# Cross-attention with three single-bank score buffers and three half-unit maxima buffers in PSUM

## The edit

The two score banks become three (two again in the last group, whose output tiles take the third), and the two maxima buffers of two banks become three of one bank. Each half of a unit (512 keys) has its own bank, its own semaphore step and its own reduction; one more reduction at the end of each group joins the 16 x 2 halves into the 16 maxima, and the transpose of the maxima waits for that.

```diff
--- before.py
+++ after.py
@@ -598,6 +598,7 @@
         acc = sb("acc", [P, HPG, S])
         cT = sb("cT", [P, G + 1, S])
         rden = sb("rden", [P, S])
+        mx_parts = sb("mx_parts", [P, 2, UNITS, 2])
         mx = sb("mx", [P, 2, UNITS])
         top = sb("top", [UNITS, 2, 2, P], F32R)
         stats = sb("stats", [P, NT, 6])
@@ -608,8 +609,8 @@
         var = sb("var", [P, NT])
         rstd = sb("rstd", [P, NT])
         shift = sb("shift", [P, NT])
-        ps_s = [ctx.enter_context(nc.psum_tensor(f"c_ps_s{n}", [P, S], F32)) for n in range(2)]
-        ps_mx = [ctx.enter_context(nc.psum_tensor(f"c_ps_mx{n}", [P, S2], F32)) for n in range(2)]
+        ps_s = [ctx.enter_context(nc.psum_tensor(f"c_ps_s{n}", [P, S], F32)) for n in range(3)]
+        ps_mx = [ctx.enter_context(nc.psum_tensor(f"c_ps_mx{n}", [P, S], F32)) for n in range(3)]
         ps_pv = ctx.enter_context(nc.psum_tensor("c_ps_pv", [P, S], F32))
         ps_job = ctx.enter_context(nc.psum_tensor("c_ps_job", [P, S], F32))
 
@@ -631,6 +632,7 @@
         hi_ready = sem("hi_ready")
         mx_done = sem("mx_done")
         mx_taken = sem("mx_taken")
+        mx_joined = sem("mx_joined")
         inverted = sem("inverted")
         normalised = sem("normalised")
         stats_ready = sem("stats_ready")
@@ -657,7 +659,7 @@
             if n < len(FIRST):
                 return (ps_job, ps_pv)[n % 2][:]
             if job[0] == "out" and job[1] == B - 1:
-                return ps_mx[job[2] // 2][:, job[2] % 2 * S:(job[2] % 2 + 1) * S]
+                return (ps_mx + ps_s[2:])[job[2]][:]
             return ps_job[:]
 
         def before_in_bank(job):
@@ -678,6 +680,14 @@
 
         def pair_tile(n):
             return probs[:, n % PROB_RING]
+
+        def score_bank(n):
+
+            return ps_s[n % (3 if n < SLOTS * (GROUPS - 1) else 2)][:]
+
+        def mx_bank(i, m, c):
+
+            return ps_mx[(2 * (UNITS * i + m) + c) % 3][:]
 
         def exp_tile(n):
             return probs[:, n // 2 % PROB_RING, n % 2, :]
@@ -861,7 +871,7 @@
                     act.wait_ge(pv_done, old // 2 + 1)
                     of, kt, p = old // (2 * KVT), old // 2 % KVT, old % 2
                     act.wait_ge(summed, ADDS * of + 2 * (max(kt, 1) - 1) + p + 1)
-                nc.scalar.activation(exp_tile(n), ps_s[n % 2][:], ACT.Exp).then_inc(exp_done, 1)
+                nc.scalar.activation(exp_tile(n), score_bank(n), ACT.Exp).then_inc(exp_done, 1)
 
             def take_context(i):
                 act.wait_ge(pv_done, KVT * (i + 1))
@@ -926,7 +936,7 @@
                                              wv[:, n, :], start=n == 0, stop=n == KT - 1)
                 elif kind == "ext":
 
-                    pe.wait_ge(mx_taken, UNITS * (job[1] + 1))
+                    pe.wait_ge(mx_joined, job[1] + 1)
                     i = nc.tensor.matmul(to[0:UNITS, 0:P], mx[:, job[1] % 2, :], ident[:], start=True, stop=True)
                 elif kind == "den":
                     of = job[1]
@@ -949,7 +959,8 @@
                             pe.wait_ge(normalised, G * (b + 1))
                     else:
                         if piece == 0:
-                            pe.wait_ge(mx_taken, UNITS * GROUPS)
+                            pe.wait_ge(mx_taken, 2 * UNITS * GROUPS)
+                            pe.wait_ge(exp_done, SLOTS * (GROUPS - 1))
                         pe.wait_ge(normalised, G * b + piece + 1 + (t if piece == G - 1 else 0))
                     if b == 0 and t == 0 and piece == 0:
                         pe.wait_ge(wo_in, 16)
@@ -965,22 +976,23 @@
                     pe.wait_ge(stack_in[g], STACK_IN * (i // G + 1) - (0 if g else FIRST_HEADS_IN))
                 if i == 0 and t == 0:
                     pe.wait_ge(head_in[j], 16 * 3)
-                seq = UNITS * i + m
-                if seq >= 2:
-                    pe.wait_ge(mx_taken, seq - 1)
                 for c in range(2):
-                    n = nc.tensor.matmul(ps_mx[m % 2][:, c * S:(c + 1) * S], q[0:MX_ROWS, g, j, t * P:(t + 1) * P],
-                                         k[0:MX_ROWS, g, c * S:(c + 1) * S], start=True, stop=True)
-                n.then_inc(mx_done, 1)
+                    seq = 2 * (UNITS * i + m) + c
+                    if seq >= 3:
+                        pe.wait_ge(mx_taken, seq - 2)
+                    nc.tensor.matmul(mx_bank(i, m, c), q[0:MX_ROWS, g, j, t * P:(t + 1) * P],
+                                     k[0:MX_ROWS, g, c * S:(c + 1) * S], start=True, stop=True).then_inc(mx_done, 1)
 
             def scores(i, s):
                 g, kt, j = i % G, s // HPG, s % HPG
                 n = SLOTS * i + s
                 if s == 0:
                     pe.wait_ge(top_in, TOP_IN * (i + 1))
-                if n >= 2:
+                if i == GROUPS - 1:
                     pe.wait_ge(exp_done, n - 1)
-                nc.tensor.matmul(ps_s[n % 2][:], k[:, g, kt * P:(kt + 1) * P], q[:, g, j, :], start=True, stop=True).then_inc(s_done, 1)
+                elif n >= 3:
+                    pe.wait_ge(exp_done, n - 2)
+                nc.tensor.matmul(score_bank(n), k[:, g, kt * P:(kt + 1) * P], q[:, g, j, :], start=True, stop=True).then_inc(s_done, 1)
 
             def values(i, kt):
                 b, g = i // G, i % G
@@ -1049,8 +1061,15 @@
                                                    op1=ALU.subtract).then_inc(job_split, 1)
 
             def maxima(i, m):
-                dve.wait_ge(mx_done, UNITS * i + m + 1)
-                nc.vector.tensor_reduce(out=mx[:, i % 2, m:m + 1], in_=ps_mx[m % 2][:], axis=AX.X, op=ALU.max).then_inc(mx_taken, 1)
+                for c in range(2):
+                    seq = 2 * (UNITS * i + m) + c
+                    dve.wait_ge(mx_done, seq + 1)
+                    nc.vector.tensor_reduce(out=mx_parts[:, i % 2, m, c:c + 1], in_=mx_bank(i, m, c), axis=AX.X,
+                                            op=ALU.max).then_inc(mx_taken, 1)
+                if m == UNITS - 1:
+                    dve.wait_ge(mx_taken, 2 * UNITS * (i + 1))
+                    nc.vector.tensor_reduce(out=mx[:, i % 2, :], in_=mx_parts[:, i % 2], axis=AX.X,
+                                            op=ALU.max).then_inc(mx_joined, 1)
 
             def invert(i, piece):
```

## The program it belongs to

```python
Q = (query @ Wq).reshape(b, q_len, G, Hpg, dh)      # 4 x 512 x 4 x 4 x 32
K = (key @ Wk).reshape(b, kv_len, G, dh)            # 4 x 1024 x 4 x 32
V = (value @ Wv).reshape(b, kv_len, G, dh)
Q = Q / math.sqrt(dh)
scores = jnp.einsum('bqghd,bkgd->bghqk', Q, K)
...
scores = scores + m * rel[None, None, None]         # a slope per head times key minus query position
scores = jnp.where(mask[:, None, None, None, :], scores, neg)
w = jax.nn.softmax(scores, axis=-1)
out = jnp.einsum('bghqk,bkgd->bqghd', w, V)
out = out.reshape(b, q_len, G * Hpg * dh)
return out @ Wo
```

## Where the time went without the edit

| | before |
|---|---|
| median of 3 runs (lowest to highest) | 1349.82 us (1349.17 to 1352.15) |
| the profiled execution | 1350.31 us, span 1348.5 us |
| mean granted TensorE clock | 0.961 |
| busy: TensorE | 1180.7 us, 88% |
| busy: VectorE | 842.8 us, 63% |
| busy: GpSimd | 755.8 us, 56% |
| busy: ScalarE | 648.6 us, 48% |
| first and last score weight load start | 342.9 and 958.9 us |

### Profiler output for the unedited kernel

How to read it: one execution, slowest core, us unless ns; L and a number is a source line. 1 busy time by engine, 2 the same in 40 slices (tenths; PEclk the granted TensorE clock), 3 DMA queues, 4 the chain that set the end, 5 groups by cost and what they waited for, 6 DMA issues and landing times. The chain is left out here.

```text
span 1348.5 us, 14689 instructions
## 1 busy us (share of the span) xinstructions
PE 1180.7 (88%) x5274; PEld 594.1 (44%) x5306; DVE 842.8 (63%) x1059; ACT 648.6 (48%) x1064; POOL 755.8 (56%) x423
## 2 busy tenths in 40 slices
PE   6999897978899999999999999988658888888865
PEld 2443433444444454445444454433225545555443
DVE  1778586865666656666666556752367777677562
ACT  0153445430555555465546555454325564655553
POOL 2010011100699888988888898879425565564561
PEclk9999898997899999999999999988979999999997
DMA  9375263404401113112121211040020000000000
GB/s 345 119 306 179 70 202 96 170 34 121 129 13 32 38 27 98 25 36 48 27 74 25 48 36 37 14 135 1 0 68 1 17 9 16 17 9 17 17 16 16
DMA packets 43927, 90.53 MB, mean 67 GB/s; under 512 B 6424, under 2 KB 22684, under 8 KB 43184
## 3 DMA queue, kind: packets, MB, share of 16 engines
q1 hardware_dynamic: 33840, 53.59, 13.7%
q0 software_dynamic: 6112, 32.27, 6.7%
q10 hardware_dynamic: 3904, 3.74, 0.9%
HBM read 59.15 MB, written 12.47 MB: 53 GB/s over the span
## 5 line engine op out<-in xcount | busy, mean ns | idle before, releaser
L816 POOL TENSOR_TENSOR c_acc<-c_acc,c_probs 128x1024 f32<-128x1024 f32 x186 | 435.6, 2376 | 8.4 <-ACT c_probs L864 7.7
L864 ACT ACTIVATE c_probs<-c_ps_s 128x512 f32<-128x512 f32 x512 | 295.1, 599 | 244.1 <-PE c_ps_s L983 229.0
L1053 DVE TENSOR_REDUCE c_mx<-c_ps_mx 128x1 f32<-128x1024 f32 x256 | 303.9, 1213 | 160.0 <-PE c_ps_mx L972 158.6
L983 PE MATMUL c_ps_s<-c_q,c_k 128*128 128x512 f32 x512 | 273.7, 556 | 24.6 <-ACT c_probs L864 13.9
L310 PE MATMUL a_ps_qkv<-a_w_qkv,a_xT 128*128 128x512 f32 x384 | 175.3, 617 | 13.7 <-DMA a_xT<-in_xT_t 7.6
L972 PE MATMUL c_ps_mx<-c_k,c_q 101*128 101x512 f32 x512 | 172.6, 419 | 5.4 <-DMA c_q<-parts_later 2.8
L983 PEld LDWEIGHTS c_ps_s<-c_q,c_k 128*128 128x128 f32 x512 | 94.9, 191 | 185.8 <-ACT c_probs L864 108.5
L997 PE MATMUL c_ps_pv<-c_probs,parts_later 128*32 128x512 f32 x1024 | 138.1, 612 | 0.9 <-ACT c_probs L864 0.9
L816 POOL TENSOR_TENSOR c_acc<-c_probs 128x1024 f32<-128x1024 f32 x32 | 75.3, 2376 | 111.6 <-PE c_ps_job L938 63.5
L310 PEld LDWEIGHTS a_ps_qkv<-a_w_qkv,a_xT 128*128 128x128 f32 x384 | 75.8, 199 | 109.1 <-issue 93.7
L972 PEld LDWEIGHTS c_ps_mx<-c_k,c_q 101*128 101x128 f32 x512 | 98.4, 197 | 50.6 <-issue 24.1
(11 more groups left out here) (171 smaller groups left out, 1725.2 us busy)
## 6 DMA issues: line engine op xcount, KB each, us to landing
parts_later<-in_w_ffn POOLq DMA_DIRECT2D x32, 768.0 KB, 6.5
c_q<-parts_later SPq DMA_DIRECT2D x188, 64.0 KB, 2.0
ctxT<-in_ctxT SPq DMA_DIRECT2D x4, 2048.0 KB, 9.2
w_quantized<-a_w_ints POOLq DMA_DIRECT2D x18, 384.0 KB, 3.3
c_k<-parts_later SPq DMA_DIRECT2D x48, 128.0 KB
out<-f_res SPq DMA_DIRECT2D x16, 256.0 KB, 2.0
a_w_qkv<-in_w_qkv SPq DMA_DIRECT2D x3, 1024.0 KB, 11.3
a_xT<-in_xT_t SPq DMA_DIRECT2D x12, 256.0 KB, 5.6
```

Source lines behind the costliest of these rows:

```text
L816: nc.gpsimd.tensor_tensor(to, old, pair_tile(n), ALU.add).then_inc(summed, 1)
L864: nc.scalar.activation(exp_tile(n), ps_s[n % 2][:], ACT.Exp).then_inc(exp_done, 1)
L983: nc.tensor.matmul(ps_s[n % 2][:], k[:, g, kt * P:(kt + 1) * P], q[:, g, j, :], start=True, stop=True).then_inc(s_done, 1)
L1053: nc.vector.tensor_reduce(out=mx[:, i % 2, m:m + 1], in_=ps_mx[m % 2][:], axis=AX.X, op=ALU.max).then_inc(mx_taken, 1)
```

## A guess before measuring

TensorE's in-order issue was taken to bound the stage. Gains of 1.2 and 0.5 us less 1.2 us gave 0.5 to 0.6 us a group, 9 us over 15 groups: 1341 us, range 1326 to 1360.

## Timing with the edit

Run time went up by 0.69%.

The changed kernel took 1359.92 us (median of 5 runs, 1358.27 to 1363.37) beside 1350.44 us for the kernel before (5 runs, 1349.17 to 1352.85). The ratio is 1.0069, with a 95% interval of 1.0052 to 1.0087: slower by 0.7%, about 9.5 us. The profiled execution took 1359.92 us, with a span of 1358.1 us at a mean granted clock of 0.963 (0.961 before).

What follows compares the result with a forecast made beforehand.

Steps and rivals of the forecast that it cites:

- The limit of the stage: Changed stage, about 40 us a group: TensorE looks full and issues in order, so a waiting matmul holds everything behind it.
- The reductions' time: VectorE: a reduction of 512 takes about 0.68 us; 2.4 us more a group, within its 11 us of idle time.
- the joining reduction: End of each group on VectorE: it ends long before the transpose and costs nothing.
- The cost of the shorter lead: Neighbouring slots without a job: a unit's second half waits about 0.3 us, four times a group, costing 1.2 us.
- The gain of the third score bank: TensorE's waits for ScalarE: 0.2 us bare, some six times a group, 1.2 us, plus 0.5 us at the end.
- The end: End of each group: the banks bring the transpose earlier by 0.5 us; the 4.2 us from transpose to load stays.
- The rival written down for the slower side: Reductions hold TensorE 0.3 us in 12 of 16 units, 3.6 us a group against 1.7 gained: 1378 us; slower 0.31.

## Afterwards

### Why the prediction was wrong

**The main cause.** A group has 32 slots, one score tile in each, and 16 units, each of two maxima matmuls of 512 keys, its halves. The change takes one of four maxima banks away, and that bank was TensorE's lead over VectorE. With three banks, a unit's second half can't be issued before the first half of the unit before it is reduced; TensorE issues in order, so the scores, value matmuls and side jobs behind wait too. With everything of the maxima's part but two score banks, the kernel took 1364.6 us with three maxima banks and 1350.4 us with four, against 1349.6 us before: the lost bank costs 14.2 us, the split and joined reductions about 1 us (no more than 3.5 us at the end of the interval). The third score bank gave back only about 5 us, so that a forecast gain of 9 us became a loss of 9.5 us. By the ratios that is +0.12% for the split, +0.96% for the lead and -0.39% for the score bank: +0.69%, the result.

**The limit of the stage: right.** The prediction took TensorE's program order to be what turns a wait for ScalarE or VectorE into time. The traces bear that out: behind the score of slot 16 of one group no score was issued for 1.96 us (0.81 us before), because one maxima matmul was held, while VectorE still had 98.3 us of idle time in 400 us. The Trainium skill ("TensorE: Matmul & The Clock Gate", section "Step-by-step: what each phase is for") says that matmuls keep program order and only weight loads are pulled ahead; no later matmul passed the held one here.

**The reductions' time: right.** 0.68 us for 512 elements was forecast and 678 ns measured. That the added 2.4 us a group would fit into VectorE's idle time, and that the joining reduction (0.19 us, ended well before the transpose) would cost nothing, is borne out in sum: with four banks for the halves, and all this work in place, the kernel stayed within 0.3% of the one before. The step looked at VectorE, ScalarE and GpSimd as engines with time to spare; GpSimd does hold TensorE in the second group, as told below.

**The cost of the shorter lead: right in sum, by luck.** The prediction set 0.3 us in four pairs of neighbouring units, 1.2 us a group. Between three and four maxima banks, both with two score banks, the traces differ by 1.08 us a group. The place was not as forecast: over half of it, 0.60 us, lies behind the score of slot 16, where a reciprocal of 1.2 us stands in VectorE's queue ahead of the reductions that the banks wait for. The other pairs have 0.23 us (slot 13), 0.15 us (slot 7) and less. The prediction looked at the reductions alone in that queue. With the reciprocal cut to 8 columns in both kernels the excess behind slot 16 fell from 0.65 to 0.23 us, but the changed kernel was still 0.57% slower than the one before, so the reciprocal lengthens one wait and is not the cause by itself. Its share, by the traces perhaps half, is not settled.

**The gain of the third score bank: the step that failed.** The prediction took 1.7 us a group: 0.2 us in six slots without a side job, 1.2 us, and 0.5 us at the end. Between two and three score banks, with three maxima banks in both, the traces differ by 0.03 us a group up to the score of slot 23 and by 0.44 us from there on: 0.47 us a group. The end was sized about right; the 1.2 us was not there. With 1.7 us replaced by 0.47 and the rest of the sum kept, the prediction would have been 0.7 us slower a group, 11 us over 15 groups, 1361 us. (The forecast also took 9 us for 15 groups where its terms, 0.5 us a group, give 7.5 us. The rival written down for the slower side put 3.6 us a group on the reductions; 1.1 us was enough, because the gain was missing.)

**Why it was not there.** The prediction read 0.2 us of bare wait in one slot and counted it six times in each of 15 groups. Three things stood against that.

First, the slot that it read lies in the group that starts at 607.96 us, one of a kind that has no side job in its first seven slots. With the reductions cut to 128 columns, so that three maxima banks cost nothing, the third score bank shortened the six regular groups of that kind by 0.9 us each, up to the score of slot 23. Four regular groups with side jobs in those slots changed by less than 0.1 us. No run moves the side jobs, so this reason is read from the traces and not isolated.

Second, VectorE took part of it: with full reductions the same six groups gained only 0.14 to 0.56 us each. That is about 3 us of the whole and does not decide it, since with short reductions the third bank was still worth only 4 to 6 us (1349.47 us with two score banks against 1343.65 us with three).

Third, in the second group GpSimd took it: TensorE's wait for the sums of the exponentials there grew with the third bank from 2.28 to 4.70 us with short reductions, and from 0.42 to 1.53 us with full ones, and that group came out longer, so the scores of the first group had come sooner in vain.

Besides, idle time shown ahead of a weight load was no measure of what could be saved. Between the two kernels with short reductions the waits for ScalarE ahead of the scores shrank by 34 us, and the time from the first to the last score by 7.6 us. The idle time ahead of the value matmuls, which need the same exponentials as the scores had been waiting for, grew by 11.8 us, and that ahead of each group's first score, which needs the stored maxima, by 8.3 us. The rest can't have been bare, since the time between first and last score doesn't show it; that it lay under matmuls still running fits the overlap that the timeline shows, and no run isolates it.

### What to carry to other kernels

The banks of PSUM are a budget of lead: before moving one from a ring to another, ask for each ring how long the reader can be kept away by the other work in its queue (here a reciprocal of 1.2 us ahead of reductions of 0.68 us), not whether its busy time fits. Both kernels divide eight banks in this stage: two for scores, four for maxima, one for values and one for side jobs before, and three, three, one and one after. By the Trainium skill ("PSUM — Partial Sum Buffer", section "Specifications (TRN2)") a partition has eight banks, so none was spare.

An idle time ahead of a weight load is no saving until the next consumer of the same producer has been looked at: when a score no longer waits for an exponential, the value matmul behind it may. And a saving read in one group should be counted only for groups with the same side jobs. Splitting the units into halves did not make up for the lost bank here: 14.2 us remained. No run has three banks without the split.

### What was not expected of the hardware

Splitting a reduction of 1,024 elements from PSUM into two of 512 costs VectorE 144 ns more (twice 678 against 1,212 ns), and the kernel nothing that is clear of the measurement: 1.0012, with 0.9998 to 1.0026. With reductions of 128 columns, at 286 ns, where VectorE does less than half of its reduction work of before, the kernel with two score banks was only 0.15% faster than before: the shorter reductions bought back what the lost bank had cost, and hardly more. No run has the short reductions with four banks.
